# Graph attention layer with residual and layer norm on 8192 rows: who issues the first adjacency strips and x, squares of eight rows, and another order of the three products

## The chip, the cores and the metric

One core of one Trainium2 chip. The metric is the device time of one execution in microseconds (us). The engines are PE (matrix products; PEld is its weight load), DVE (vector), ACT (scalar activations), POOL and SP; SP issues most transfers. Transfers can be issued by SP, ACT and POOL, each into a queue of its own, and all queues are served by the same 16 DMA engines.

## What is computed

```python
in_fts = context @ W_common.T                       # context 8192x512
left  = in_fts @ w_left  + b_left
right = in_fts @ w_right + b_right
logits = left[:, None] + right[None, :]             # 8192x8192
logits = where(logits >= 0, logits, 0.2 * logits)
logits = where(adj <= 0, -inf, logits)              # adj 8192x8192, zeros and ones
x = layernorm(x + relu(softmax(logits, -1) @ x))    # x 8192x256
```

## The kernel before

The kernel first folds the weights: `v_right` and `v_left` are vectors of 512, and right and left are dot products of the context rows with them. The context (16.8 MB) comes in eight chunks of 2 MB on SP's queue (`load_context`, L237); DVE takes the dots (L523). From the dots come two tables of exponentials, packed so that each 32-bit word holds a high and a low half of 16 bits: `tab` for the columns and `arow` for the rows.

The adjacency matrix then comes in 256 strips of 32 rows. A strip is laid over 128 partitions in four quarters: partitions 32q to 32q+31 hold columns 2048q to 2048q+2047 of its 32 rows, so one quarter is one transfer of 32 partitions by 8 KB (`strip_quarter`, L209). There are four strip buffers. ACT turns zeros and ones into a mask (`keep`, L432), DVE selects the table words (`masked`, L672) and transposes them in 32x32 blocks into `T` (`transposed`, L718). Four strips make a group of 128 output rows, and `T` holds two groups. PE multiplies a group with x: for each of 64 blocks of 128 nodes there are three products of 257 columns, high words by high x (L362), low words by high x (L363) and high words by low x (L365). In group 0 the last kind comes behind the others, in a loop of its own (L373).

x lies in `X16` as a high and a low half, scaled by a common power of two. So x must be whole before it can be split: ACT takes sums of squares per partition as x arrives (`square_sums`, L396, in five chunks `XCH` of 16, 16, 16, 8 and 8 rows a partition), DVE and PE make from their maximum the scale (`x_factors`, L601 to L617, result `Fx`), ACT writes the high halves (L401) and DVE and POOL the low ones (L621, L311). A chunk of x comes in four quarters by partitions too (`x_quarter`, L214), in rows of 1 KB: a quarter of 16 rows is 512 KB, one of 8 rows 256 KB. Rows 0 to 31 land in `xs2`, rows 32 to 63 in the half of `T` that group 1 will use.

Before the change SP issues quarters 0 and 1 of strips 0 to 3 and of x, and POOL quarters 2 and 3. Behind its part of x SP issues a block of context for the next left dots (L234, 1 MB in rows of 2 KB) and then strip 4, 5, 6 and 7 (each when the strip that had its buffer is transposed). `spread_left` (L336) is a small product in 32 bits on PE that brings the left values of sixteen strips to all partitions; it needs DVE's L511. After every group the rows are divided, added to x, normalised and stored.

Of the kernel before, what the change touches and what calls it, by code (L numbers as in the profile page):

```python
# [24 lines left out]
def build(nc, x, adj, ctx_in, w_common, w_left, b_left, w_right, b_right, out):  # L25
# [12 lines left out]
    XW = XL  # L38
# [6 lines left out]
    SW = 4  # L45
# [18 lines left out]
    with stack:  # L64
# [74 lines left out]
        square_junk = psum2[:, :, :].rearrange("p b k -> p (b k)")  # L139
# [45 lines left out]
        s_adjp = [sem(f"adj_by_pool_in{b}") for b in range(NB)]  # L185
        s_xq = [sem(f"x_by_pool_in{c}") for c in range(NX)]
# [21 lines left out]
        def strip_quarter(queue, n, q, done=None):  # L208
            queue.dma_start(strip[q * B:(q + 1) * B, n % NB, :],  # L209
                            adj[n * B:(n + 1) * B, q * NQ:(q + 1) * NQ]).then_inc(done or s_adj[n % NB], 16)  # L210

        def x_quarter(queue, c, q, done):
            j0, j1 = XCH[c]
            queue.dma_start(xrows(j0, j1 - j0)[q * B:(q + 1) * B, :, :],  # L214
                            x[q * NQ + j0 * B:q * NQ + j1 * B, :].rearrange("(j p) d -> p j d", p=B)).then_inc(done, 16)

        @block.sync
        def _(sp):
# [32 lines left out]
            for n in range(NB):  # L251
                for q in (0, 1):
                    strip_quarter(sp, n, q)
            sp.wait_ge(s_dot, 2 * CT)
            for c in range(NX):
                for q in (0, 1):
                    x_quarter(sp, c, q, s_x[c])
# [26 lines left out]
        def _(pool):  # L284
# [7 lines left out]
            pool.wait_ge(s_ctx[NCH - 2], 16)  # L292
            pool.wait_ge(s_v, 2)
            for n in range(NB):
                for q in (2, 3):
                    strip_quarter(nc.gpsimd, n, q, s_adjp[n])
            pool.wait_ge(s_dot, 2 * CT)
            for c in range(NX):
                for q in (2, 3):
                    x_quarter(nc.gpsimd, c, q, s_xq[c])  # L300
# [23 lines left out]
        def _(pe):  # L324
# [28 lines left out]
            for g in range(NG):  # L353
# [4 lines left out]
                for i, jb in enumerate(order if g == 0 else range(JB)):  # L358
# [4 lines left out]
                    nc.tensor.matmul(ps[o][:, 0:D + 1], lo, X16[:, jb, 0:D + 1], start=False, stop=False)  # L363
                    if g > 0:
                        m = nc.tensor.matmul(ps[o][:, 0:D + 1], hi, X16[:, jb, XL:XL + D + 1], start=False,  # L365
                                             stop=(i == JB - 1))
# [9 lines left out]
                if g % LB == 1 and g // LB + 1 < NLB:  # L376
                    spread_left(g // LB + 1)

        @block.scalar
        def _(act):  # L380
            act.wait_ge(s_one, 3)
            nc.scalar.activation(warm, zero, ACT.Exp)
            act.wait_ge(s_arg, 2)
# [5 lines left out]

            def square_sums(c):  # L390
                act.wait_ge(s_x[c], 32)
                act.wait_ge(s_xq[c], 32)
                for j in range(XCH[c][0], XCH[c][1], SW):
                    if j >= SW:
                        act.wait_ge(s_ss, j // SW)
                    nc.scalar.activation(square_junk, xrows(j, SW).rearrange("p j d -> p (j d)"), ACT.Square,  # L396
# [30 lines left out]
            def keep(n):  # L427
                s = strip[:, n % NB, :]
                if n < NB:
                    act.wait_ge(s_adjp[n], 32)  # L430
                act.wait_ge(s_adj[n % NB], 64 * (n // NB) + 32)
# [21 lines left out]
            with act.If(general == 0):  # L453
                for n in range(NB):
                    keep(n)
# [21 lines left out]
            with act.Else():  # L477
                for c in range(NX):
                    square_sums(c)
# [12 lines left out]
        def _(dve):  # L492
# [92 lines left out]
            def one_columns():  # L585
                nc.vector.tensor_scalar(X16[:, :, D], F[:, :], FSCALE, None, ALU.mult).then_inc(s_one_col, 1)
                dve.wait_ge(s_one_col, 1)
                nc.vector.scalar_tensor_tensor(out=X16[:, :, XL + D], in0=F[:, :], scalar=FSCALE, in1=X16[:, :, D],
                                               op0=ALU.mult, op1=ALU.subtract).then_inc(s_one_col, 1)

# [224 lines left out]
```

## Time and profile before

| | before |
|---|---|
| time, median of 3 runs | 1499.91 us (1498.17 to 1501.06) |
| the profiled execution | 1500.9 us, of which the span of its instructions 1499.1 us |
| PE busy | 1375.4 us (92%), 12334 matmuls |
| DVE busy | 1304.8 us (87%) |
| ACT busy | 646.4 us (43%) |
| POOL busy | 82.6 us (6%) |
| DMA | 329.59 MB, 220 GB/s over the span |

The span is the time from the first instruction to the last; all instants below are microseconds from its start. A busy share over the whole span averages over stages with different limits, so the stages have to be looked at one by one. Queue q1 is that of the transfers which SP issues, q0 that of POOL's.

### The profile page before, as it was taken

The numbers are of one execution on the slowest core, as the hardware profiler recorded it, in microseconds if no ns is written. First come the engines' busy times: TensorE is split into PE (matmuls) and PEld (weight loads), VectorE is DVE, ScalarE is ACT, GpSimd is POOL, SyncE is SP. The second block draws the span as 40 slices with busy tenths as digits, with TensorE's granted clock in tenths as the row PEclk, the third lists the DMA queues.
The fourth block names the chain that finished last, engine by engine and source line by source line (L and its number), as shares of the span: only waits on it lengthen the run. The fifth ranks groups of instructions, "written<-read, shape, count | busy, mean of one in ns | idle before, by whom it ended". The sixth has DMA issues, their size and how long they took to land.

```text
span 1499.1 us, 28348 instructions
## 1 busy us (share of the span) xinstructions
PE 1375.4 (92%) x12334; PEld 1208.4 (81%) x12334; DVE 1304.8 (87%) x1156; ACT 646.4 (43%) x691; POOL 82.6 (6%) x225
## 2 busy tenths in 40 slices
PE   1007899999999999999999999999999999999998
PEld 0004788888888888888888888888888888888887
DVE  6929999898998989898998989898998999899981
ACT  0158444444544444443544444443544444444431
POOL 0201100000000000000000000000000000000000
PEclk7557999999999999999999999999999999999999
DMA  9993998989989898989889898999889898998860
GB/s 378 285 223 92 230 244 216 240 217 234 227 219 225 212 245 202 240 219 233 223 215 228 215 233 215 232 225 235 221 217 231 214 233 211 234 222 221 208 171 11
DMA packets 83471, 329.59 MB, mean 220 GB/s; under 512 B 19728, under 2 KB 40208, under 8 KB 49552
## 3 DMA queue, kind: packets, MB, share of 16 engines
q1 hardware_dynamic: 81776, 321.47, 84.6%
q0 software_dynamic: 1568, 6.29, 1.7%
q8 instruction: 96, 1.57, 0.5%
q14 instruction: 31, 0.25, 0.1%
HBM read 319.29 MB, written 8.39 MB: 219 GB/s over the span
## 4 chain that ended last, share of the span: by engine, by line
PE 88%; SPq 6%; DVE 3%; DMA 2%; ACT 1%; issue 0%; POOL 0%; POOLq 0%; ACTq 0%; DVEq 0%
PE ps L362 29%; PE ps L363 29%; PE ps L365 29%; SPq L214 4%; DMA T<-in_x_dram 1%; DVE strip L672 1%; SPq L209 1%; DVE X L621 1%; SPq L237 1%; DMA strip<-in_adj_dram 1%; DVE T L718 1%; ACT ps L396 1%; ACT X L401 0%; ACT strip L432 0%; PE pt L336 0%
## 5 line engine op out<-in xcount | busy, mean ns | idle before, releaser
L362 PE MATMUL ps<-X,T 128*128 128x257 f16 x4096 | 1125.9, 275 | 8.7 <-ACT X L401 8.7
L363 PE MATMUL ps<-X,T 128*128 128x257 f16 x4096 | 1125.5, 275 | 0.0
L365 PE MATMUL ps<-X,T 128*128 128x257 f16 x4032 | 1102.3, 273 | 0.0
L432 ACT ACTIVATE strip<-strip 128x2048 f32<-128x2048 f32 x256 | 489.3, 1911 | 502.7 <-DMA strip<-in_adj_dram 502.7
L672 DVE SCALAR_TENSOR_TENSOR strip<-tab,arow,strip 128x2048 f32<-128x2048 f32 x256 | 597.7, 2335 | 56.9 <-ACT strip L432 55.3
L718 DVE STREAM_TRANSPOSE T<-strip 128x2048 f32<-128x2048 f32 x256 | 588.6, 2301 | 59.5 <-PE ps L365 59.4
L362 PEld LDWEIGHTS ps<-X,T 128*128 128x128 f16 x4096 | 402.7, 98 | 69.5 <-ACT X L401 15.8
L363 PEld LDWEIGHTS ps<-X,T 128*128 128x128 f16 x4096 | 402.8, 98 | 50.7
L365 PEld LDWEIGHTS ps<-X,T 128*128 128x128 f16 x4032 | 394.3, 98 | 49.7
L411 ACT ACTIVATE xs<-ps,small 128x256 f32<-128x256 f32 x64 | 30.3, 473 | 140.5 <-DVE small L723 140.5
L317 POOL TENSOR_SCALAR small<-small 128x1 f32<-128x1 f32 x64 | 12.2, 190 | 1270.6 <-ACT xs L419 1270.6
L415 ACT ACTIVATE small<-small 128x1 f32<-128x1 f32 x64 | 13.0, 203 | 121.2 <-DVE xs L728 121.0
L348 PE MATMUL pt<-ident,small 128*1 128x128 f32 x1 | 0.4, 373 | 49.5 <-DVE small L601 49.5
L348 PEld LDWEIGHTS pt<-ident,small 128*1 128x1 f32 x1 | 0.1, 79 | 49.5 <-DVE small L601 49.5
L424 ACT ACTIVATE xs<-xs,small 128x256 f32<-128x256 f32 x64 | 37.5, 586 | 3.6 <-POOL small L321 3.6
L506 DVE SCALAR_TENSOR_TENSOR xs<-xs,vl 128x512 f32<-128x512 f32 x56 | 36.3, 648 | 0.0
L319 POOL TENSOR_TENSOR small<-small 128x1 f32<-128x1 f32 x64 | 35.1, 549 | 5.3
L419 ACT ACTIVATE xs<-xs,small 128x256 f32<-128x256 f32 x64 | 32.6, 509 | 2.1
L723 DVE RECIPROCAL small<-ps 128x1 f32<-128x1 f32 x64 | 8.8, 138 | 27.2 <-PE ps L365 27.2
L728 DVE SCALAR_TENSOR_TENSOR xs<-xs,small 128x256 f32<-128x256 f32 x64 | 29.5, 461 | 1.1 <-ACT xs L411 1.1
L523 DVE SCALAR_TENSOR_TENSOR tab<-T,ps 128x512 f32<-128x512 f32 x32 | 20.9, 727 | 7.8 <-DMA T<-in_L_gnn_context_dram 7.8
L336 PE MATMUL pt<-L,R 128*128 128x16 f32 x32 | 5.1, 234 | 23.5 <-DVE L L511 23.5
(93 smaller groups left out, 222.8 us busy)
## 6 DMA issues: line engine op xcount, KB each, us to landing
strip<-in_adj_dram SPq DMA_DIRECT2D x1016, 256.0 KB, 4.7
xs<-in_L_gnn_context_dram SPq DMA_DIRECT2D x14, 1024.0 KB, 9.8
T<-in_L_gnn_context_dram SPq DMA_DIRECT2D x4, 2048.0 KB, 17.6
X<-in_L_gnn_context_dram SPq DMA_DIRECT2D x4, 2048.0 KB, 34.1
xs<-in_x_dram SPq DMA_DIRECT2D x64, 128.0 KB, 5.2
out_dram<-xs SPq DMA_DIRECT2D x64, 128.0 KB, 5.0
gw<-in_L_gnn_context_dram SPq DMA_DIRECT2D x2, 1024.0 KB, 17.4
xs<-in_x_dram SPq DMA_DIRECT2D x4, 512.0 KB, 48.3
```

What stands on the lines that cost most here:

```text
L214: queue.dma_start(xrows(j0, j1 - j0)[q * B:(q + 1) * B, :, :], x[q * NQ + j0 * B:q * NQ + j1 * B, :].rearrange("(j p) d -> p j d", p=B)).t ...
L319: nc.gpsimd.tensor_tensor(st(5, o), st(4, o), power, ALU.pow).then_inc(s_rstd, 1)
L362: nc.tensor.matmul(ps[o][:, 0:D + 1], hi, X16[:, jb, 0:D + 1], start=(i == 0), stop=False)
L363: nc.tensor.matmul(ps[o][:, 0:D + 1], lo, X16[:, jb, 0:D + 1], start=False, stop=False)
L365: m = nc.tensor.matmul(ps[o][:, 0:D + 1], hi, X16[:, jb, XL:XL + D + 1], start=False, stop=(i == JB - 1))
L411: nc.scalar.activation(y[:, o, :], ps[o % 2][:, 0:D], ACT.Relu, scale=st(0, o)).then_inc(s_y, 1)
L419: nc.scalar.activation(junk_row, y[:, o, :], ACT.Square, bias=st(2, o), accum_out=st(3, o)).then_inc(s_var, 1)
L424: nc.scalar.activation(y[:, o, :], y[:, o, :], ACT.Identity, scale=st(5, o), bias=st(6, o)).then_inc(s_out, 1)
L432: nc.scalar.activation(s, s, ACT.Relu, scale=KEEP).then_inc(s_m, 1)
L506: nc.vector.scalar_tensor_tensor(out=junk, in0=rows[:, q, :], scalar=1.0, in1=vl[:, :], op0=ALU.mult, op1=ALU.mult, accum_out=l4[:, q:q + ...
L672: nc.vector.scalar_tensor_tensor(out=s, in0=tab[:, :], scalar=arow[:, n:n + 1], in1=s, op0=ALU.max, op1=ALU.min).then_inc(s_p, 1)
L718: nc.vector.transpose(T[:, o, :, k * B:(k + 1) * B], strip[:, b, :].rearrange("p (j i) -> p j i", i=B)).then_inc(s_t, 1)
```

## The change

Strips 0 to 3 are issued by SP alone, all four quarters each. x is dealt over SP and ACT: of chunks 0 and 1 SP issues quarters 0 and 3 and ACT quarters 1 and 2; of chunks 2, 3 and 4 SP issues quarter 0 and ACT the other three. ACT issues its first four when context chunk 5 has landed, the three of chunk 2 ahead of `keep(0)`, the three of chunk 3 between `keep(1)` and `keep(2)`, the three of chunk 4 behind `keep(3)`. POOL issues none. The squares are taken over 8 rows at a time and their products go to SBUF (a part of `X` that is free then) and not to PSUM. The column of ones moves from ahead of DVE's wait for the squares into `x_factors`. PE's three products come as high by high, high words by low x, low words by high x, and `spread_left` moves from the end of every fourth group into the middle of the next.

```diff
-    SW = 4
+    SW = 8
@@ SP
             for n in range(NB):
-                for q in (0, 1):
-                    strip_quarter(sp, n, q)
+                load_strip(n)
             sp.wait_ge(s_dot, 2 * CT)
             for c in range(NX):
-                for q in (0, 1):
-                    x_quarter(sp, c, q, s_x[c])
+                for q in (0, 3) if c < 2 else (0,):
+                    x_quarter(sp, c, q)
@@ POOL
-            pool.wait_ge(s_ctx[NCH - 2], 16)
-            pool.wait_ge(s_v, 2)
-            for n in range(NB):
-                for q in (2, 3):
-                    strip_quarter(nc.gpsimd, n, q, s_adjp[n])
-            pool.wait_ge(s_dot, 2 * CT)
-            for c in range(NX):
-                for q in (2, 3):
-                    x_quarter(nc.gpsimd, c, q, s_xq[c])
@@ PE
                     nc.tensor.matmul(ps[o][:, 0:D + 1], hi, X16[:, jb, 0:D + 1], start=(i == 0), stop=False)
-                    nc.tensor.matmul(ps[o][:, 0:D + 1], lo, X16[:, jb, 0:D + 1], start=False, stop=False)
                     if g > 0:
-                        m = nc.tensor.matmul(ps[o][:, 0:D + 1], hi, X16[:, jb, XL:XL + D + 1], start=False,
-                                             stop=(i == JB - 1))
+                        nc.tensor.matmul(ps[o][:, 0:D + 1], hi, X16[:, jb, XL:XL + D + 1], start=False, stop=False)
+                    m = nc.tensor.matmul(ps[o][:, 0:D + 1], lo, X16[:, jb, 0:D + 1], start=False,
+                                         stop=(g > 0 and i == JB - 1))
+                    if i == JB // 4 and g % LB == 2 and g // LB + 1 < NLB:
+                        spread_left(g // LB + 1)
-                if g % LB == 1 and g // LB + 1 < NLB:
-                    spread_left(g // LB + 1)
@@ ACT
+            act.wait_ge(s_ctx[NCH - 3], 16)
+            for c in range(2):
+                for q in (1, 2):
+                    x_quarter(nc.scalar, c, q)
...
+            def rest_of_x(c):
+                for q in (1, 2, 3):
+                    x_quarter(nc.scalar, c, q)
...
-                act.wait_ge(s_x[c], 32)
-                act.wait_ge(s_xq[c], 32)
+                act.wait_ge(s_x[c], 64)
                 for j in range(XCH[c][0], XCH[c][1], SW):
-                    if j >= SW:
-                        act.wait_ge(s_ss, j // SW)
-                    nc.scalar.activation(square_junk, xrows(j, SW).rearrange("p j d -> p (j d)"), ACT.Square,
+                    nc.scalar.activation(Xflat[:, j * XW:j * XW + SW * D], xrows(j, SW).rearrange("p j d -> p (j d)"), ACT.Square,
                                          accum_out=SS[:, j // SW:j // SW + 1]).then_inc(s_ss, 1)
...
-                for n in range(NB):
-                    keep(n)
+                rest_of_x(2)
+                keep(0)
+                keep(1)
+                rest_of_x(3)
+                keep(2)
+                keep(3)
+                rest_of_x(4)
@@ DVE, in x_factors
                 nc.vector.tensor_reduce(ssx, SS[:, :], AX.X, ALU.max).then_inc(s_sc, 1)
+                nc.vector.tensor_scalar(X16[:, :, D], F[:, :], FSCALE, None, ALU.mult).then_inc(s_one_col, 1)
                 dve.wait_ge(s_bc, 2)
                 nc.vector.tensor_reduce(mxc[0:1, :], pt[0:1, P:2 * P], AX.X, ALU.max).then_inc(s_dg, 1)
+                dve.wait_ge(s_one_col, 1)
+                nc.vector.scalar_tensor_tensor(out=X16[:, :, XL + D], in0=F[:, :], scalar=FSCALE, in1=X16[:, :, D],
+                                               op0=ALU.mult, op1=ALU.subtract).then_inc(s_one_col, 1)
```

On SP, from the last of the context transfers to strips 4 to 11, these stood before (`strip<-in_adj_dram` is a strip quarter, `xs` and `T<-in_x_dram` a quarter of x, `gw` the next left rows):

```order
L249 DMA bias<-in_L_gnn_b_left_dram 128x1
L209 DMA strip<-in_adj_dram 32x2048 x8
L214 DMA xs<-in_x_dram 32x16x256 x4
L214 DMA T<-in_x_dram 32x16x256 x2
L214 DMA T<-in_x_dram 32x8x256 x4
L234 DMA gw<-in_L_gnn_context_dram 128x4x512
L209 DMA strip<-in_adj_dram 32x2048 x32
```

and there these stand now:

```order
L246 DMA bias<-in_L_gnn_b_left_dram 128x1
L206 DMA strip<-in_adj_dram 32x2048 x16
L211 DMA xs<-in_x_dram 32x16x256 x4
L211 DMA T<-in_x_dram 32x16x256
L211 DMA T<-in_x_dram 32x8x256 x2
L231 DMA gw<-in_L_gnn_context_dram 128x4x512
L206 DMA strip<-in_adj_dram 32x2048 x32
```

SP's queue has twice the strip quarters and 3.1 MB of x where it had 4.2 MB; what follows x is the same.

On ACT, from its first activation to the first high halves of x, these stood before:

```order
L382 ACTIVATE small<-small 128x1
L384 ACTIVATE E<-E 128x80
L386 ACTIVATE F<-F 128x64
L388 TENSOR_LOAD small
L453 COMPARE_AND_BRANCH
L432 ACTIVATE strip<-strip 128x2048 x4
L396 ACTIVATE ps,SS<-xs 128x1024 x8
L396 ACTIVATE ps,SS<-T 128x1024 x8
L401 ACTIVATE X<-T,Fx 128x256 x13
```

and there these stand now:

```order
L211 DMA xs<-in_x_dram 32x16x256 x4
L375 ACTIVATE E<-E 128x80
L377 ACTIVATE F<-F 128x64
L379 TENSOR_LOAD small
L443 COMPARE_AND_BRANCH
L211 DMA T<-in_x_dram 32x16x256 x3
L422 ACTIVATE strip<-strip 128x2048 x2
L211 DMA T<-in_x_dram 32x8x256 x3
L422 ACTIVATE strip<-strip 128x2048 x2
L211 DMA T<-in_x_dram 32x8x256 x3
L388 ACTIVATE X,SS<-xs 128x2048 x4
L388 ACTIVATE X,SS<-T 128x2048 x4
```

Thirteen transfers, 5.2 MB of x, have come onto ACT, nine of them between the exponentials and the squares; sixteen squares have become eight.

On PE, where group 1 ended and group 2 began, these stood before (L336 is `spread_left`):

```order
L363 MATMUL ps<-X,T 128x257
L365 MATMUL ps<-X,T 128x257
L336 MATMUL pt<-L,R 128x16 [waits left_by_strip_ready]
L362 MATMUL ps<-X,T 128x257 [waits quotient_ready,words_transposed]
L363 MATMUL ps<-X,T 128x257
```

and this stands inside group 2 now (L349 is high by high, L351 high words by low x, L352 low words by high x):

```order
L349 MATMUL ps<-X,T 128x257
L351 MATMUL ps<-X,T 128x257
L352 MATMUL ps<-X,T 128x257
L323 MATMUL pt<-L,R 128x16 [waits left_by_strip_ready]
L349 MATMUL ps<-X,T 128x257
```

The small product has moved 17 blocks into the group, and the high words are now loaded twice in a row.

## Rows read from the trace of the kernel before

**Rows 1.** Page, PE's busy tenths in 40 slices of 37.5 us.

```profile
PE   1007899999999999999999999999999999999998
```

**Rows 2.** Windows: us, busy us of each engine, granted PE clock, DMA share, GB/s.

```profile
181.00:1469.00 1288.00, 1287.85 (x11718) 1144.75 (x11719) 1170.51 (x888) 568.76 (x562) 56.67 (x183) 1.00 0.89 222
```

**Rows 3.** Timeline, ACT: start, us, line, operation [idle before, releaser].

```profile
62.88 0.27 ACT L384 ACTIVATE E<-E 128x80 f32<-128x80 f32 x1 [60.67 <-DVE E L558]
...
74.40 1.91 ACT L432 ACTIVATE strip<-strip 128x2048 f32<-128x2048 f32 x1 [1.97 <-DMA strip<-in_adj_dram]
90.82 1.03 ACT L396 ACTIVATE ps<-xs 128x1024 f32<-128x1024 f32 x1 [14.51 <-DMA xs<-in_x_dram]
...
92.00 1.03 ACT L396 ACTIVATE ps<-xs 128x1024 f32<-128x1024 f32 x1
...
101.44 1.03 ACT L396 ACTIVATE ps<-T 128x1024 f32<-128x1024 f32 x1 [0.76 <-DMA T<-in_x_dram]
...
110.82 0.19 ACT L396 ACTIVATION_READ_ACCUMULATOR ps<-T 128x1 f32 x1
113.55 5.30 ACT L401 ACTIVATE X<-T,Fx 128x256 f16<-128x256 f32 x13 [2.54 <-DVE Fx L617]
118.75 1.90 ACT L432 ACTIVATE strip<-strip 128x2048 f32<-128x2048 f32 x1
```

**Rows 4.** Timeline, DVE, the columns of ones and x_factors.

```profile
84.98 0.26 DVE L586 TENSOR_SCALAR X<-F 128x64 f16<-128x64 f32 x1
85.27 0.43 DVE L588 SCALAR_TENSOR_TENSOR X<-F,X 128x64 f16<-128x64 f32 x1
111.04 0.17 DVE L601 TENSOR_REDUCE small<-SS 128x1 f32<-128x16 f32 x1 [25.35 <-ACT ps L396]
111.68 0.28 DVE L603 TENSOR_REDUCE small<-pt 1x1 f32<-1x128 f32 x1 [0.47 <-PE pt L348]
112.63 0.16 DVE L605 TENSOR_SCALAR small<-pt 128x1 int32<-128x1 int32 x1 [0.67 <-PE pt L350]
```

**Rows 5.** Timeline, POOL and SP: when transfers are issued, how long issuing takes.

```profile
45.26 4.12 POOL L209 DMA_DIRECT2D strip<-in_adj_dram  x8 [43.80 <-DMA X<-in_L_gnn_context_dram]
49.98 28.94 SPq L214
94.73 1.02 SPq L234 DMA_DIRECT2D gw<-in_L_gnn_context_dram  x1
```

**Rows 6.** DMA from 25 to 42 us, context alone.

```profile
DMA packets 496, 7.27 MB, mean 427 GB/s; under 512 B 52, under 2 KB 52, under 8 KB 52
```

**Rows 7.** DMA from 72 to 84 us, x by POOL (q0) beside x by SP (q1).

```profile
DMA packets 1368, 3.13 MB, mean 261 GB/s; under 512 B 108, under 2 KB 771, under 8 KB 1367
q0 software_dynamic: 683, 2.44, 79.4%
q1 hardware_dynamic: 684, 0.68, 25.2%
```

**Rows 8.** DMA from 90 to 99 us, x by SP alone.

```profile
DMA packets 1867, 1.84 MB, mean 204 GB/s; under 512 B 71, under 2 KB 1867, under 8 KB 1867
```

**Rows 9.** DMA from 99 to 104 us, x and the rows of 2 KB.

```profile
DMA packets 695, 0.88 MB, mean 176 GB/s; under 512 B 34, under 2 KB 497, under 8 KB 695
```

**Rows 10.** DMA from 114 to 124 us, strips alone.

```profile
DMA packets 427, 2.30 MB, mean 230 GB/s; under 512 B 146, under 2 KB 146, under 8 KB 146
```

**Rows 11.** Timeline, PE and DVE, from group 1 to group 2.

```profile
181.15 0.40 PE L336 MATMUL pt<-L,R 128*128 128x16 f32 x2 [1.88 <-DVE L L511]
181.39 0.27 PE L362 MATMUL ps<-X,T 128*128 128x257 f16 x1
181.50 0.27 PE L363 MATMUL ps<-X,T 128*128 128x257 f16 x1
181.61 0.27 PE L365 MATMUL ps<-X,T 128*128 128x257 f16 x1
...
180.96 0.13 DVE L511 TENSOR_TENSOR L<-small 128x16 f32<-128x16 f32 x1
```

More of the change, by code:

```diff
@@ L138, in build @@
         ps = [psum2[:, i, :] for i in range(2)]
-        square_junk = psum2[:, :, :].rearrange("p b k -> p (b k)")
         pt = stack.enter_context(nc.psum_tensor("pt", [P, 512], F32))
@@ L184, in build @@
         s_adj = [sem(f"adj_in{b}") for b in range(NB)]
-        s_adjp = [sem(f"adj_by_pool_in{b}") for b in range(NB)]
-        s_xq = [sem(f"x_by_pool_in{c}") for c in range(NX)]
         s_m = sem("mask_or_exponentials_ready")
@@ L206, in build, with strip_quarter, x_quarter @@
         block = stack.enter_context(nc.Block())
-        def strip_quarter(queue, n, q, done=None):
+        def strip_quarter(queue, n, q):
             queue.dma_start(strip[q * B:(q + 1) * B, n % NB, :],
-                            adj[n * B:(n + 1) * B, q * NQ:(q + 1) * NQ]).then_inc(done or s_adj[n % NB], 16)
-        def x_quarter(queue, c, q, done):
+                            adj[n * B:(n + 1) * B, q * NQ:(q + 1) * NQ]).then_inc(s_adj[n % NB], 16)
+        def x_quarter(queue, c, q):
             j0, j1 = XCH[c]
             queue.dma_start(xrows(j0, j1 - j0)[q * B:(q + 1) * B, :, :],
-                            x[q * NQ + j0 * B:q * NQ + j1 * B, :].rearrange("(j p) d -> p j d", p=B)).then_inc(done, 16)
+                            x[q * NQ + j0 * B:q * NQ + j1 * B, :].rearrange("(j p) d -> p j d", p=B)).then_inc(s_x[c], 16)
         @block.sync
@@ L428, in keep @@
                 s = strip[:, n % NB, :]
-                if n < NB:
-                    act.wait_ge(s_adjp[n], 32)
-                act.wait_ge(s_adj[n % NB], 64 * (n // NB) + 32)
+                act.wait_ge(s_adj[n % NB], 64 * (n // NB + 1))
                 nc.scalar.activation(s, s, ACT.Relu, scale=KEEP).then_inc(s_m, 1)
@@ L477, in _ @@
             with act.Else():
+                for c in range(2, NX):
+                    rest_of_x(c)
                 for c in range(NX):
@@ L583, in _ @@
             general = dve.value_load(flag.bitcast(I32)[0:1, 0:1])
[L585 to L589, printed above, removed]
             def second_left_dots():
@@ L593, in second_left_dots @@
                 for q in range(LB):
-                    left_dot(1, q, lctx01, Xflat[:, q % 2 * CIN:(q % 2 + 1) * CIN])
+                    left_dot(1, q, lctx01, Thalf[0][:, q % 2 * CIN:(q % 2 + 1) * CIN])
                     if q < LB - 1:
@@ L685, in chain @@
                     dve.wait_ge(s_gen, n * GEN + step[0])
-                if isinstance(n, int) and n < NB:
-                    dve.wait_ge(s_adjp[n], 32)
-                dve.wait_ge(s_adj[b], use * 64 - 32)
+                dve.wait_ge(s_adj[b], use * 64)
                 chain(nc.vector.scalar_tensor_tensor(out=s, in0=s, scalar=0.0, in1=tab[:, :], op0=ALU.is_le,
@@ L756, in _ @@
                     if n == SG:
-                        one_columns()
                         x_factors()
@@ L774, in _ @@
                 general_tables()
-                one_columns()
                 x_factors()
```

## The prediction

> **What bounds the kernel now.** I read the page's slices first, to find the stage where something can be won or lost. PE is nearly idle in the first three slices, fills up in the next two, and is full to the end [rows 1]. The windows confirm it: from 181 to 1469 us PE is busy 1287.85 of 1288.00 us at the full granted clock [rows 2]. There DVE and ACT have slack, so the time is "when does PE become full" plus a fixed amount of products. A change matters if it moves that start or PE's step from product to product.
>
> So I read the start. ACT waits 14.51 us for the first chunk of x, until 90.82, and has to wait again for the third, until 101.44; its last square's read ends at 111.01 and `Fx` lets the high halves begin at 113.55 [rows 3]. DVE sits idle for 25.35 us before L601 [rows 4]. Behind `Fx` the order of high parts, low parts, masks and transposes is the same as before, so what moves `Fx` moves the rest by as much. What sets `Fx` is therefore the landing of the last x. The last two chunks are 64 packets of 1 KB for each DMA engine in SP's queue; x by SP alone needs 9 us x 16 engines / 1867 packets = 77 ns a packet [rows 8], 4.9 us in all, so the last x lands at about 101.4 + 4.9 = 106.3.
>
> **How the DMA engines share.** The change deals x and strips over queues, so I need the price of a packet and the rule of sharing. From 72 to 84 us POOL's queue moved 683 packets and SP's 684, though POOL's carried 2.44 MB and SP's 0.68 MB [rows 7]. The engines take one packet from each queue in turn, whatever its size. The Trainium skill says so too (DMA: Bandwidth & Descriptors, Queues, rings and completion order): each engine goes round the queues that have work, a packet at a time; by that rule, which the trace bears out, a queue of small packets loses beside one of large packets.
>
> Prices per packet on one engine: context 16 KB, 17 x 16 / 444 = 0.61 us [rows 6]; strip 8 KB, 10 x 16 / 281 = 0.57 us with its completion packets [rows 10], of which I take 0.55 for the large one and leave the small ones at nothing; rows of 2 KB, (80 - 497 x 0.077) / 198 = 0.21 us [rows 9]; x 1 KB, 0.077 us. POOL's x went in packets of about 3.6 KB on average [rows 7], SP's in 1 KB. x by ACT has no row. I take SP's 1 KB and 0.077 us; below, the two queues could go at the 261 GB/s of [rows 7], above at 0.09.
>
> **The change part by part.** *Strips and x.* One engine serves, beside SP's strips 0 to 3 (32 packets), 192 packets of x from SP and 320 from ACT, and then 32 packets of 2 KB and 32 of strips 4 to 7 from SP. A transfer ends with a small completion packet that takes a turn in its queue (71 packets under 512 B in [rows 8] beside 1796 of x), so I count 333 turns for ACT's x and 199 for SP's.
> - ACT starts when context chunk 5 lands. Chunk 6 released POOL at 45.26 [rows 5]; a chunk takes 2.10 MB / 427 GB/s = 4.9 us [rows 6], so 40.3.
> - Beside context chunks 6 and 7: 16 large packets and some 18 small (biases, completions) on SP's side. 9.8 + 34 x 0.077 = 12.4, until 52.7; ACT has had 34 turns.
> - Beside strips 0 to 3: 32 large and 16 completions. 32 x 0.55 + 48 x 0.077 = 21.3, until 74.0; ACT has had 82. The last strip landed for ACT at 74.40 before [rows 3], so the strips themselves are about where they were.
> - x from both: SP's 199 turns, 199 x 2 x 0.077 = 30.6, until 104.6. ACT has had 281; 52 are left, chunk 4's and a little more.
> - Now SP's queue goes on to what stood behind x. Beside the 2 KB rows: 32 x 0.21 + 33 x 0.077 = 9.3, until 113.9; 19 left.
> - Beside strips 4 and 5: 19 turns against 12.7 large packets, 12.7 x 0.55 + 19 x 0.077 = 8.4, until 122.3.
>
> Before, the rows behind x could not overtake it, since SP's own part of x was the last. Now ACT's part is the last, and each of its 1 KB packets waits for one of up to 8 KB.
>
> The same working on the kernel before gives: context to about 48, 32 strip packets to 66, POOL's x, 74 turns of 12 x 16 / 683 = 0.281 us [rows 7], to 87, SP's remaining 192 turns to 102. The last x really landed at about 106.3, some 4 us later (landing, and a slow beginning of the stage). I add 4: the last x lands at 126.3. Two bounds for that term are 2 and 5.
>
> *Squares.* A square of 4 rows takes 1.18 us from start to start; twice the width costs as much more as a mask of 2048 against a square of 1024, 1.91 - 1.03 = 0.88 [rows 3]. So 2.06 for 8 rows, and 16.5 for all instead of 18.9. All but the last are hidden now: it ends at 126.3 + 2.1 = 128.4, against 111.0. **+17.4 us**. No row shows a square written to SBUF; the mask's 1.91 us already goes from SBUF to SBUF, so I take it as it is.
>
> *Issuing by ACT.* An issue that finds room takes about 1.0 us; one that does not holds its engine, 28.94 us for one of x on SP [rows 5]. ACT's first four stand ahead of the exponentials of 62.88 [rows 3]; about three quarters fit ahead, so the fourth is let go near 53, in time. The three of chunk 2 are held until some 130 of ACT's turns are done, at about 81. So `keep(0)` comes at 81 instead of 63, and the other masks at 83, 90 and 92. DVE ends group 0's strips at about 103 instead of 85. It isn't needed before `Fx`, now about 131: that wait covers it with 28 us to spare. Without cover each us would count. This stops ACT, not the transfers, whose queue stays full. Strips 4 to 7, queued behind DVE's transposes, are issued from about 90 on, in time to overtake. They land by about 134; `keep(4)` wants its strip at 118.75 + 17.4 = 136.2 [rows 3].
>
> *Column of ones.* 0.26 and 0.43 us of DVE move behind L601, into its waits of 0.47 and 0.67 for PE [rows 4]: nothing; without cover, 0.7.
>
> *spread_left.* PE waited 1.88 us for L511 before group 2, but group 2's last transpose ended only as L511 began, at 180.96, and PE's first product came at 181.39 [rows 11]. Now it can start right then: **-0.4 us**. Later ones had no wait: 1287.85 of 1288 [rows 2].
>
> *Order of products.* The step is 0.11 us from L362 to L363, where only the weights change, and to L365, where both do [rows 11]. The same weights twice in a row has no row. If a repeated load saved all but the 257 columns at 2.4 GHz, 107.1 ns, 4032 products would win 2.9 ns each, 11.7 us; nothing excludes a small loss. I take 0, since the step didn't depend on what changed.
>
> *POOL* is freed of ten microseconds in which nothing else waited.
>
> Sum against the profiled execution: 1500.9 + 17.4 - 0.4 = 1517.9. That execution is 1.0 above the median of the runs, so 1516.9, say **1517**. Its own range, with 0.07 to 0.09 for a packet of the two queues (-3 and +5) and the landing term (-2 and +1), is 1511 to 1523.
>
> **The rivals.** *Only bytes count.* The strips behind x don't get ahead, since the queues of SP and ACT share by bytes, or ACT's is served first. The Trainium skill's rule that issuing from several engines saves only issue time, because all run on the same 16 engines and interleave (same page, Issuing engines are not separate DMA queues), would read so. In numbers of rows: 40.3 + 9.8 + 17.6 + 512 x 0.077 = 107.1, + 4, + 2.1 = 113.2: +2.2 us, 1501.7 by the median. Against it stand the equal packet counts [rows 7].
>
> *Faster: two queues fill the engines.* SP and POOL together moved 261 GB/s, SP alone 204 [rows 7, 8]. If SP's and ACT's x do that, and ACT's isn't overtaken, 8.39 MB take 32.1 us from 67.5: 99.6, + 4, + 2.1 = 105.7, so -5.3 and -0.4: 1494.2. It decides from a last landing before 106.3 (3 us gained: last square's end at 108.4). Against it: 261 came with packets of 3.6 KB in one queue.
>
> *Completions take no turn.* Then ACT has 16, 48 and 240 of 320 packets by 101.1, and 80 left go beside 2 KB rows (to 110.3) and all of strips 4 to 7 (to 130.4), the last 16 to 131.6; + 4 + 2.1 = 137.7, +26.3: 1526.
>
> **How the numbers follow.** What a measurement can tell here is 0.2%, 3 us. The forecast has 0.58, the late rival 0.13, bytes alone 0.15, the faster one 0.12, and 0.02 is for anything else. Slower by over 0.2%: 0.58 + 0.13 and 0.04 of the bytes case; within: 0.11 of it and a little; faster: 0.13. The range of 8 in 10 runs from 1500, which leaves the faster case out, to 1527, which takes the late one in.
>
> **What would show it.** The last square should start near 126 with a wait for x, and L601 near 128 (before 111.04). In the DMA windows from 106 to 120 packets of 1 KB and of 8 KB should share two queues in equal numbers. ACT's issues of chunk 2 should last over 10 us together and `keep(0)` begin after 75. PE should have no wait at `spread_left` and a step of 0.11 us. The prediction is wrong if the last square begins before 112, or if PE's step changes.

## The result, and the profile after

The changed kernel takes 1512.74 us (median of 4 runs, 1509.74 to 1515.36) against 1500.05 for the kernel before in runs beside it (4 runs, 1498.17 to 1501.06). The ratio is 1.0088, with a 95% interval from 1.0072 to 1.0103: slower by 0.9%, clear of noise. Its profiled execution has a span of 1510.4 us, 11.3 more than the 1499.1 before.

The page's slices of the kernel after, in tenths:

```profile
PE   1006899999999999999999999999999999999998
PEclk7556999999999999999999999999999999999999
```

PE fills up in the same slices and is full behind them [rows 1]. So the time is again in the start. ACT's timeline there (start, duration, engine, line, operation, and in brackets the idle time ahead with what ended it):

```profile
39.87 9.55 ACTq L211 DMA_DIRECT2D xs<-in_x_dram  x4
62.22 0.27 ACT L375 ACTIVATE E<-E 128x80 f32<-128x80 f32 x1 [60.00 <-DVE E L555]
62.99 13.12 ACTq L211 DMA_DIRECT2D T<-in_x_dram  x3
76.17 1.91 ACT L422 ACTIVATE strip<-strip 128x2048 f32<-128x2048 f32 x1 [13.54 <-issue]
...
104.48 1.90 ACT L388 ACTIVATE X<-T 128x2048 f32<-128x2048 f32 x1
118.16 1.91 ACT L388 ACTIVATE X<-T 128x2048 f32<-128x2048 f32 x1 [11.69 <-DMA T<-in_x_dram]
122.69 5.30 ACT L393 ACTIVATE X<-T,Fx 128x256 f16<-128x256 f32 x13 [2.53 <-DVE Fx L612]
```

The issues of chunk 2 hold ACT for 13.12 us, so `keep(0)` begins at 76.17 instead of 62.88. That costs nothing yet. What costs is the last square: it waits 11.69 us for the last chunk of x, and the high halves begin at 122.69, 9.14 us later than in [rows 3]. DVE shows how little the late masks matter:

```profile
95.21 4.49 DVE L711 STREAM_TRANSPOSE T<-strip 128x2048 f32<-128x2048 f32 x2
...
120.19 0.16 DVE L592 TENSOR_REDUCE small<-SS 128x1 f32<-128x8 f32 x1 [20.50 <-ACT X L388]
```

It ends group 0's strips at 99.7, and then still stands idle for 20.50 us [rows 4]. Now the transfers. The DMA windows from 78 to 92, 100 to 104 and 106 to 118 us (q10 is ACT's queue, q1 SP's; packets, MB, share of 16 engines):

```profile
DMA packets 3139, 3.12 MB, mean 223 GB/s; under 512 B 96, under 2 KB 3139, under 8 KB 3139
q10 hardware_dynamic: 1570, 1.56, 57.2%
q1 hardware_dynamic: 1569, 1.56, 55.0%
...
DMA packets 726, 1.20 MB, mean 300 GB/s; under 512 B 39, under 2 KB 387, under 8 KB 702
q1 hardware_dynamic: 364, 0.85, 76.5%
q10 hardware_dynamic: 362, 0.35, 33.5%
...
DMA packets 864, 3.05 MB, mean 254 GB/s; under 512 B 197, under 2 KB 528, under 8 KB 535
q1 hardware_dynamic: 501, 2.71, 90.4%
q10 hardware_dynamic: 363, 0.34, 13.1%
```

In the first, both queues carry x, packet for packet. In the second SP's queue has come to the left rows and the first of strip 4 (0.85 MB in 364 packets), and ACT's still gets a turn for each of SP's. In the third, ACT's last 0.34 MB share the engines with 2.71 MB of SP's, nearly all of it strips 4 and up: the transfers that nobody waits for yet have overtaken the one for which the kernel waits. ACT's queue runs empty in that window. While it is full, from 106 to 110 us, the counts are again equal:

```profile
DMA packets 320, 1.01 MB, mean 251 GB/s; under 512 B 66, under 2 KB 210, under 8 KB 217
q1 hardware_dynamic: 161, 0.86, 88.4%
q10 hardware_dynamic: 159, 0.15, 17.7%
```

Of these 320 packets, 144 are ACT's 1 KB of x and 110 are SP's of 2 and 8 KB; the two queues come out even only with the 66 small packets of under 512 B counted in. So the small packets that end a transfer take a turn too.

PE's timeline between groups 1 and 2:

```profile
186.47 0.27 PE L352 MATMUL ps<-X,T 128*128 128x257 f16 x1
190.32 0.32 PE L349 MATMUL ps<-X,T 128*128 128x257 f16 x1 [3.57 <-DVE T L711]
190.44 0.41 PE L351 MATMUL ps<-X,T 128*128 128x257 f16 x1
190.65 0.42 PE L352 MATMUL ps<-X,T 128*128 128x257 f16 x1
190.86 0.42 PE L349 MATMUL ps<-X,T 128*128 128x257 f16 x1
```

Group 2 begins at 190.32, 8.93 us later than in [rows 11]: 9.14 of `Fx`, less 0.2 to 0.3 of `spread_left`. From there to the end it is 1510.4 - 190.32 = 1320.1 us, before 1499.1 - 181.39 = 1317.7. That is 2.4 us which are not in the start of x. The rows name a part: the step is 0.21 us, not 0.11. Windows of PE (duration; busy and count for PE, PEld, DVE, ACT, POOL; granted clock, DMA share, GB/s), from 191 to 200 and then to 1450 us:

```profile
191.00:200.00 9.00, 9.00 (x72) 7.46 (x71) 8.96 (x8) 4.30 (x3) 0.00 (x0) 0.84 0.97 237
...
200.00:1450.00 1250.00, 1250.00 (x11376) 1112.53 (x11375) 1138.35 (x867) 554.86 (x550) 55.77 (x180) 1.00 0.89 224
```

The same windows before have 85 products at clock 1.00, and 11377 at 1.00:

```profile
191.00:200.00 9.00, 9.00 (x85) 7.99 (x83) 8.83 (x8) 3.22 (x6) 0.94 (x3) 1.00 1.05 284
...
200.00:1450.00 1250.00, 1250.00 (x11377) 1111.08 (x11375) 1137.83 (x861) 557.47 (x547) 54.80 (x177) 1.00 0.90 224
```

So the new order of products changed nothing in 1250 us, and a short stretch at half clock behind group 1 lost some 13 to 16 steps of 0.11 us.

### The profile page after: what moved, and what is told of

It reads as the page before. It is cut to its first block, busy times and chain, and to the rows that moved or that the text cites. A ratio compares the mean times of both kernels' runs of the same rounds, so it can differ in the third digit from the quotient of the medians.

```text
span 1510.4 us, 28322 instructions
## 1 busy us (share of the span) xinstructions
PE 1377.4 (91%) x12334; PEld 1209.4 (80%) x12334; DVE 1304.9 (86%) x1156; ACT 642.7 (43%) x675; POOL 72.4 (5%) x207
## 4 chain that ended last, share of the span: by engine, by line
PE 87%; DVE 5%; DMA 4%; ACTq 1%; ACT 1%; issue 0%; SPq 0%; POOL 0%; POOLq 0%; DVEq 0%
PE ps L349 29%; PE ps L351 29%; PE ps L352 29%; DVE tab L520 2%; DMA T<-in_x_dram 2%; ACTq L211 1%; DMA T<-in_L_gnn_context_dram 1%; DVE strip L667 1%; DVE X L616 1%; DVE T L711 1%; DMA strip<-in_adj_dram 1%; ACT strip L422 1%; ACT X L393 0%; DVE tab L503 0%; ACT X L388 0%
## 5 line engine op out<-in xcount | busy, mean ns | idle before, releaser
L349 PE MATMUL ps<-X,T 128*128 128x257 f16 x4096 | 1125.6, 275 | 10.7 <-ACT X L393 7.1
L352 PE MATMUL ps<-X,T 128*128 128x257 f16 x4096 | 1125.5, 275 | 0.0
L351 PE MATMUL ps<-X,T 128*128 128x257 f16 x4032 | 1101.6, 273 | 0.0
L349 PEld LDWEIGHTS ps<-X,T 128*128 128x128 f16 x4096 | 403.1, 98 | 73.7 <-ACT X L393 17.1
L352 PEld LDWEIGHTS ps<-X,T 128*128 128x128 f16 x4096 | 403.2, 98 | 50.3
L351 PEld LDWEIGHTS ps<-X,T 128*128 128x128 f16 x4032 | 394.8, 98 | 48.9
L416 ACT ACTIVATE xs<-xs,small 128x256 f32<-128x256 f32 x64 | 37.5, 586 | 3.6 <-POOL small L308 3.6
```

The costliest lines, as they stand in the source:

```text
L349: nc.tensor.matmul(ps[o][:, 0:D + 1], hi, X16[:, jb, 0:D + 1], start=(i == 0), stop=False)
L352: m = nc.tensor.matmul(ps[o][:, 0:D + 1], lo, X16[:, jb, 0:D + 1], start=False, stop=(g > 0 and i == JB - 1))
L416: nc.scalar.activation(y[:, o, :], y[:, o, :], ACT.Identity, scale=st(5, o), bias=st(6, o)).then_inc(s_out, 1)
```

## The experiments

The theory: an engine takes one packet of each queue in turn; after the change ACT's queue ends last, and each of its packets waits for a packet of what stood behind x in SP's queue. Rivals: ACT's held issues or its squares in SBUF cost the time; or the order of products does. Ratios are to the kernel before on the same chip, with 95% intervals; the experiments ran on several chips, so ratios compare better than times. Times of rows are of the one profiled execution of each kernel. Diffs are cut to the lines that tell.

**1. The overtaking taken away.** SP lets the left rows go only when x is whole. An edit of the kernel after:

```diff
             for c in range(NX):
                 for q in (0, 3) if c < 2 else (0,):
                     x_quarter(sp, c, q)
+            for c in range(NX):
+                sp.wait_ge(s_x[c], 64)
             sp.wait_ge(s_ld, LB)
             load_left_rows(1)
```

> The changed kernel, but SP waits until all of x has landed before it issues the next left rows and strips 4 to 7. Theory A (the loss is ACT's last part of x, which what stands behind x in SP's queue overtakes packet by packet): ACT's rest goes alone, about 52 packets at 0.08 us behind 100 us, so the last x lands near 107, the last square ends near 109, and the time falls from 1512.7 to about 1501 (1499 to 1504). Rival B (x is slower on two queues of 1 KB packets as a whole, whatever follows it): the last x stays at 113 or later and the time at 1508 or more. Rival C (ACT, held by its issues, delays masks and squares): no change, 1511 to 1514.

Measured: 1500.77 us, 0.9993 [0.9984, 1.0002], as theory A had it. All of the loss is gone, with ACT's issues and the squares as after. ACT's timeline:

```profile
94.13 1.91 ACT L390 ACTIVATE X<-xs 128x2048 f32<-128x2048 f32 x1 [3.12 <-issue]
...
107.39 1.89 ACT L390 ACTIVATE X<-T 128x2048 f32<-128x2048 f32 x1
111.90 5.30 ACT L395 ACTIVATE X<-T,Fx 128x256 f16<-128x256 f32 x13 [2.53 <-DVE Fx L614]
```

The squares run back to back from 94.13: now ACT, held by its own issues until then, bounds the start, not x. So the held issues have a price once x is in time, but after the change they had none.

**2. The queues end together.** Chunks 2 to 4 dealt two and two, no wait added:

```diff
-                for q in (0, 3) if c < 2 else (0,):
+                for q in (0, 3):
                     x_quarter(sp, c, q)
...
-                for q in (1, 2, 3):
+                for q in (1, 2):
                     x_quarter(nc.scalar, c, q)
```

> The changed kernel, but of chunks 2 to 4 SP issues quarters 0 and 3 and ACT quarters 1 and 2, so SP's own part of x is the last again, with no added wait. Theory A: the last x lands near 106 to 108, 1500 to 1503. Rival B: 1508 or more. Rival C: ACT issues 10 transfers instead of 13 and is held a little less; the time falls by 1 to 3 us only.

Measured: 1499.74 us, 0.9985 [0.9976, 0.9994], just under theory A's 1500 to 1503; high halves from 111.16. The three quarters that moved from ACT to SP are the whole loss. Its DMA window from 78 to 92 us is nearly that of the kernel after (230 GB/s against 223), so the engines didn't work better; they worked on other packets:

```profile
DMA packets 3261, 3.22 MB, mean 230 GB/s; under 512 B 118, under 2 KB 3261, under 8 KB 3261
q10 hardware_dynamic: 1632, 1.61, 56.3%
q1 hardware_dynamic: 1629, 1.61, 56.1%
```

**3. The transfers alone**, in the kernel before: strips and x dealt as after, the masks' order with `rest_of_x` as after; squares of 4 rows, products and `spread_left` as before. SP's part of the edit:

```diff
                 for n in range(NB):
-                for q in (0, 1):
+                for q in (0, 2, 1, 3):
                     strip_quarter(sp, n, q)
...
-                for q in (0, 1):
+                for q in (0, 3) if c < 2 else (0,):
                     x_quarter(sp, c, q, s_x[c])
```

> The kernel before with only the transfers dealt as in the change (squares of 4 rows, products and small product as before). Theory A: the whole loss is here. The last chunk's two squares of 4 rows cost 2.4 us behind the last landing where one of 8 rows cost 2.0, so 1513 (1511 to 1515). Rival D (part of the loss is in PE's products or in the small product in the middle of a group): clearly under 1511.

**4. All but the transfers**: the kernel after, with the strips and x dealt over SP and POOL as before. SP's part of the edit:

```diff
-                load_strip(n)
+                for q in (0, 1):
+                    strip_quarter(sp, n, q)
...
-                for q in (0, 3) if c < 2 else (0,):
+                for q in (0, 1):
                     x_quarter(sp, c, q)
```

> The changed kernel with the transfers of before (strips and x by SP and POOL), so squares of 8 rows, the order of products, the small product and the column of ones alone. Theory A: the last x lands at about 106.5 as before and one square of 1.9 us follows: the last square ends near 109 instead of 111.0, 1498 (1497 to 1500). Rival D: the products cost something, 1501 or more.

Measured: the transfers alone 1511.35 us, 1.0060 [1.0043, 1.0076]; all the rest 1499.55, 0.9985 [0.9976, 0.9994]. The loss is in the transfers, and squares, column of ones, `spread_left` and products together give 1 to 4 us back. Both came out within their forecasts by theory A (1511 to 1515 and 1497 to 1500). The two don't add up to 1.0088: 1.0060 x 0.9985 is 1.0045. In its profiled execution the third kernel began its high halves even later than the kernel after, at 124.25, and its span is 1511.6, so I don't see a second mechanism in it; the difference of 6 us between product and measurement is more than the intervals allow, and stays open.

**5. One queue more for ACT**, the dose of experiment 2 the other way: ACT carries all four quarters of chunks 2 to 4.

```diff
-                for q in (0, 3) if c < 2 else (0,):
+                for q in (0, 3) if c < 2 else ():
                     x_quarter(sp, c, q)
...
-                for q in (1, 2, 3):
+                for q in (0, 1, 2, 3):
                     x_quarter(nc.scalar, c, q)
```

> The changed kernel with the suspected cost made larger: of chunks 2 to 4 ACT issues all four quarters and SP none. Theory A: about 180 of ACT's packets an engine are still out when SP's part of x ends, they share turns with the left rows and all of strips 4 to 7, and the last x lands some 6 us later than in the change, near 124: 1518 (1515 to 1522). Rival B (packets of 1 KB as such): the same as the change, 1511 to 1514.

Measured: 1519.25 us, 1.0128 [1.0108, 1.0148], inside theory A's range. ACT has two, three and four of four quarters in experiments 2, after and here, and the high halves begin at 111.16, 122.69 and 130.54:

```profile
126.00 1.91 ACT L388 ACTIVATE X<-T 128x2048 f32<-128x2048 f32 x1 [8.71 <-DMA T<-in_x_dram]
```

**6. x by POOL alone**, to see whether POOL's larger packets (some 3.6 KB, [rows 7]) make a queue of x fast. Strips 0 to 3 by SP, which waits for x ahead of the left rows:

```diff
+            pool.wait_ge(s_dot, 2 * CT)
+            for c in range(NX):
+                for q in (0, 2, 1, 3):
+                    x_quarter(nc.gpsimd, c, q)
```

> Squares, products and small product as in the change; strips 0 to 3 by SP, all of x by POOL, SP waits until x has landed before it issues the next left rows and strips 4 to 7. If a turn is a packet and POOL's packets of x are about 4 KB, x takes about 128 turns of 0.2 to 0.25 us an engine, strips 17.6 us: the last x lands near 99 instead of 106.5, the last square ends near 101, and the time is about 1491 (1488 to 1495), under both kernels. Against it: if all DMA goes at 205 GB/s whoever issues it, no gain over e4, 1498 to 1500.

**7. The same without SP's wait:**

```diff
                 load_strip(n)
-            for c in range(NX):
-                sp.wait_ge(s_x[c], 64)
             sp.wait_ge(s_ld, LB)
```

> e5 without SP's wait. Theory A: POOL's last packets of x now share turns with the left rows and strips 4 and 5, but there are four times fewer of them than of ACT's: the last x lands 3 to 6 us later than in e5, 1494 to 1497. If a queue of larger packets isn't overtaken, as e5.

Measured: 1499.08 us, 0.9992 [0.9983, 1.0001] with the wait, and 1519.04, 1.0127 [1.0106, 1.0147] without it. I missed both: the first is what "against it" said (1498 to 1500), the second is over 20 us beyond the forecast. With the wait, POOL's queue alone from 78 to 92 us:

```profile
DMA packets 851, 3.11 MB, mean 222 GB/s; under 512 B 103, under 2 KB 103, under 8 KB 839
q0 software_dynamic: 829, 3.02, 100.1%
```

Packets of 3.6 KB for 14 x 16 / 829 = 0.27 us are no faster than 1 KB for 0.077 [rows 8]. Without the wait, SP had nothing but strips ahead of the left rows. The left rows (issued at 44.26, ahead of x in POOL's queue) and strips 4 to 7 (issued from 78.23 on) ran beside x:

```profile
78.23 19.21 SPq L208 DMA_DIRECT2D strip<-in_adj_dram  x16
...
127.42 1.91 ACT L384 ACTIVATE X<-T 128x2048 f32<-128x2048 f32 x1 [2.32 <-DMA T<-in_x_dram]
```

These are 5.2 MB of others ahead of x, at 230 GB/s some 23 us, and the high halves come 131.95 - 110.40 = 21.6 us later. I had read the overtaking as an affair of small packets. It isn't: what got ahead was everything that the other queue was given before x ended, one packet for each of POOL's (609 against 612 from 78 to 95 us). And without ACT's issues the loss is the same, which takes the last ground from the rival that ACT's held issues cost the time.

**8. The halves.** Experiment 2 with SP on quarters 0 and 1 (partitions 0 to 63) and ACT on 2 and 3. The diff is against experiment 2, and its second part stands in two places, for chunks 0 and 1 and for the rest:

```diff
-                for q in (0, 3):
+                for q in (0, 1):
                     x_quarter(sp, c, q)
...
-                for q in (1, 2):
+                for q in (2, 3):
                     x_quarter(nc.scalar, c, q)
```

> e2 with the quarters dealt by halves of the partitions: SP issues quarters 0 and 1 of x and ACT 2 and 3 (in e2: 0 and 3, 1 and 2). Theory E (two queues go faster when one writes partitions 0 to 63 and the other 64 to 127, as SP and POOL did before at 261 GB/s from 72 to 84 us, against 223 to 230 of SP and ACT): x goes at 250 GB/s or more, the last x lands some 4 us earlier than in e2, about 1496 (1494 to 1498). Rival F (the queues' rate doesn't depend on where they write): as e2, 1498.5 to 1501, and 225 to 230 GB/s between 78 and 92 us.

Measured: 1492.98 us, 0.9951 [0.9938, 0.9965]: faster than both kernels, and a little more than theory E asked for. The window from 78 to 92, and ACT's timeline:

```profile
DMA packets 4504, 4.42 MB, mean 316 GB/s; under 512 B 188, under 2 KB 4504, under 8 KB 4504
...
93.53 1.91 ACT L388 ACTIVATE X<-T 128x2048 f32<-128x2048 f32 x1 [3.49 <-DMA T<-in_x_dram]
...
103.75 5.30 ACT L393 ACTIVATE X<-T,Fx 128x256 f16<-128x256 f32 x13 [2.53 <-DVE Fx L612]
```

The same bytes in packets of the same size go at 316 GB/s instead of 230. The edit changes only which quarters are in flight together. Counting the 1 KB packets along each queue of experiment 2, SP's quarters 3, 0 and 3 went from 74.8 to 89.1 us and ACT's 2, 1 and 2 from 73.5 to 87.9: both queues wrote to partitions of one half at a time. Here each writes to a half of its own. Within the kernel after the rate moved with it only in part: 259 GB/s from 90 to 92.5 us (quarter 0 beside 3), 219 from 93 to 95 (0 beside 1), but 227 from 95.3 to 97 (0 beside 2).

**9. The halves taken from SP and POOL**, in the kernel of experiment 4: SP 0 and 2, POOL 1 and 3, for strips and x (shown for the strips):

```diff
-                for q in (0, 1):
+                for q in (0, 2):
                     strip_quarter(sp, n, q)
...
-                for q in (2, 3):
+                for q in (1, 3):
                     strip_quarter(nc.gpsimd, n, q, s_adjp[n])
```

> e4 with SP issuing quarters 0 and 2 and POOL 1 and 3 of strips 0 to 3 and of x (in e4: 0 and 1, 2 and 3). Theory E: the rate from 60 to 75 us falls from 260 to about 235 GB/s, x lands 4 to 5 us later, about 1503. Rival F: as e4, 1498.5 to 1500.5.

Measured: 1500.46 us, 0.9996 [0.9985, 1.0008]. That overlaps with experiment 4 (0.9976 to 0.9994) and is rival F's time, not theory E's 1503, so in time it settles nothing. The rates do tell something. From 72 to 84 us, with x on both queues, this kernel moved

```profile
DMA packets 1182, 2.72 MB, mean 227 GB/s; under 512 B 92, under 2 KB 660, under 8 KB 1182
```

where the kernel before, which deals x and strips as experiment 4 does, moved 261 [rows 7] and experiment 4 itself 262. That is the effect of the halves a second time, with POOL's packets of 3.6 KB beside SP's of 1 KB. The time doesn't show it, as x's end here is SP's part alone, and that went faster: 225 GB/s from 90 to 99 us against 204 [rows 8]. From 55 to 75 us, with strips and x mixed, this kernel moved 237 GB/s, the kernel before 253 and experiment 4 265. The profiled execution of experiment 4 is the fastest of its eleven (1494.79 us), so its 265 is not typical.

**10. Strips by halves too**: experiment 8, and quarters 2 and 3 of strips 0 to 3 by ACT ahead of its x.

```diff
 -                load_strip(n)
+                for q in (0, 1):
+                    strip_quarter(sp, n, q)
...
             act.wait_ge(s_ctx[NCH - 3], 16)
+            act.wait_ge(s_v, 2)
+            for n in range(NB):
+                for q in (2, 3):
+                    strip_quarter(nc.scalar, n, q)
```

> Even deal by halves as before it (SP quarters 0 and 1 of x, ACT 2 and 3), and now strips 0 to 3 as well: quarters 0 and 1 by SP, 2 and 3 by ACT ahead of its x. Theory (one transfer's 32 or 64 partitions don't keep 16 engines busy, two queues on different halves do): from 55 to 75 us more than the 255 GB/s of e8; at 300 the 8.4 MB of strips take 4 to 5 us less, high parts from about 99 instead of 103.75, and 1488 to 1490. Rival (8 KB packets already fill the engines): 255 GB/s as before and 1493. Other rival: ACT's more numerous issues hold it past the exponentials and the masks come later than x; then its first squares start late by its own issues and it is as e1, 1500.

Measured: 1491.4 us, 0.9954 [0.9937, 0.9971], not told apart from experiment 8 by its interval, and over the 1488 to 1490 of the theory. From 55 to 75 us it moved 259 GB/s, experiment 8 255; x from 78 to 92 went at 343, the two queues full to the end:

```profile
55.00:75.00 20.00, 0.95 (x3) 0.57 (x3) 10.60 (x37) 1.09 (x3) 0.00 (x0) 0.50 1.05 259
78.00:92.00 14.00, 0.00 (x0) 0.00 (x0) 14.00 (x8) 12.64 (x12) 0.00 (x0) 0.50 1.10 343
```

Whether two queues of strips go faster by halves this run does not answer, because they hardly ran together. ACT's strips were issued from 39.69 and met SP's context, and then its small packets. From 52 to 58 us:

```profile
DMA packets 395, 1.21 MB, mean 202 GB/s; under 512 B 248, under 2 KB 256, under 8 KB 256
q10 hardware_dynamic: 201, 1.06, 85.1%
q1 hardware_dynamic: 194, 0.16, 15.6%
```

SP's 194 packets are nearly all of under 512 B (the biases, one number a partition, and the ends of transfers), each taking a turn beside one of ACT's 8 KB. SP's own strips began at 58, when ACT had 2 of its 16 packets an engine left. The only other figures for strips on two queues are those of SP and POOL from 52 to 58 us: 247 GB/s in the kernel before (a half each), 243 in experiment 9 (one half), and 282 in the untypical execution of experiment 4. They leave it open.

ACT bounds most of that start: held until 67.23, it computes nearly without a wait from 74.33 to the last square.

**11. The gap filled**: the kernel after, with products that nobody reads behind group 1.

```diff
                 m.then_inc(s_mm, 1)
+                if g == 1:
+                    for _ in range(30):
+                        nc.tensor.matmul(pt[:, 264:512], X16[:, 0, 0:128], X16[:, 0, 0:248], start=True, stop=True)
```

> The kernel after, and behind group 1's products 30 more products of 248 columns on operands that lie ready, into unused columns of pt; nothing reads them. They fill PE's 3.6 us gap before group 2 (186.7 to 190.3), and the results are those of the kernel after. Theory (the gap is what let the clock fall): the granted clock stays full from 191 to 194 us, 27 matmuls there instead of 17, and the time falls by 16 steps x 0.105 = 1.7 us against the kernel after, 1511.0 or a ratio of about 1.0076. Rival (the clock falls for another reason, or the 2 us are elsewhere): half clock in that stretch all the same, or full clock and 1512.7.

**12. The same in the kernel of experiment 10.**

> The kernel of e11 with the 30 idle products of e10 behind group 1. Theory of the clock: 1.7 us less than e11, if e11 has the gap over 3.6 us and the half clock behind it. Rival: as e11.

Measured: 1511.02 us, 1.0086 [1.0068, 1.0105], and 1491.7, 0.9956 [0.9941, 0.9971]: neither differs from its kernel without the filling. The clock did as expected, 31 products from 191 to 194 us at 1.00, where the kernel after has 17. But the 30 products were in the way, and the half clock had been elsewhere. PE with the 30 products, and in group 1 before them (window 163 to 166):

```profile
184.74 3.34 PE L367 MATMUL pt<-X 128*128 128x248 f16 x30
187.92 0.27 PE L349 MATMUL ps<-X,T 128*128 128x257 f16 x1
...
231.20 0.29 PE L349 MATMUL ps<-X,T 128*128 128x257 f16 x1 [0.74 <-DVE T L714]
...
163.00:166.00 3.00, 3.00 (x16) 2.11 (x14) 1.68 (x3) 1.83 (x1) 0.00 (x0) 0.50 1.05 246
```

In this execution group 1 ended later (at 184.74, 65.6 us behind the start of the high halves at 119.18; in the kernel after 64.1), and group 2 began at 187.92, 1.1 us behind its transposes (ready at 186.8); then group 3 waited 0.74 us for its own. It ended later because its half clock fell in group 1, with 16 products in 3 us, as in the kernel before. Without the filling its wait for the transposes would have been 2.1 us (184.74 to 186.8), and after such waits other kernels came back at full clock (below). So the full clock from 191 to 194 us can't be put down to the filling. And experiment 10's kernel had no half clock behind group 2's start to begin with, so experiment 12 had nothing to win. The expectation of 1.7 us is not shown by these two.

## Why the prediction was right in kind and too large

Forecast 1517, measured 1512.7; of +17.4 us at `Fx`, 9.1 came. That the time came as near as 4.3 us is in part luck: the landing was put 8.1 us too late, and 2.4 us behind group 2's start were left out. Step by step:

- **The mechanism** was right: engines go round the queues packet by packet, ACT's part of x ends last, and left rows and strips 4 to 7 get ahead of it. Shown by experiments 1, 2, 5 and 7 together and by the equal counts. ACT's issues began at 39.87 (40.3 foretold), and the counts of both queues were equal to one packet in 1570.
- **The term "last x lands at 126.3"** was mis-sized: the last square began at 118.2, 8.1 us sooner. Along the way the errors went both ways. (a) SP's queue came to strip 4 at about 105 (the engines crossed between 102 and 107), not at 113.9. Of these 9 us, some 3 are the start of x on both queues, put at 74.0: strips 0 to 3 were over by 72 (the window from 72 to 74 has 420 of 423 packets under 2 KB). 2.4 are the price of x: a packet of the two queues cost 14 x 16 / 3139 = 0.071 us, not 0.077, over 199 pairs. 3.4 are the rows of 2 KB: one with one of x cost 4 x 16 / 364 = 0.176 us, so about 0.10 for the 2 KB and not 0.21, over 32 packets; I had its price from a single stretch by subtraction [rows 9]. (b) From there ACT had 404 packets left, 25 an engine and not 19, and they took until 117, 12 us and not 8.4: 3.6 too little. (c) I had taken 4 us of landing from a difference that my own model left in the kernel before. From 116 to 118 only 6 packets of ACT's queue moved, and the square began at 118.2, so it was 1 to 2 us: some 2.8 too much.
- **The square of 8 rows** took 1.89 us from start to start, not 2.06.
- **Held issues**: `keep(0)` at 76.17, not 81; group 0's strips done at 99.7, not 103. No price, as foretold, while x is late; experiment 1 shows ACT as the bound once it isn't.
- **Column of ones** at nothing: ACT's idle time ahead of the first high half is 2.54 us before [rows 3] and 2.53 after.
- **`spread_left`**: product behind transpose 0.13 us instead of 0.43, so -0.3 of the -0.4.
- **Order of products** at 0: 11376 against 11377 in 1250 us. The bound of -11.7 us is excluded, and so is a loss.
- **Left out of the sum**: 2.4 us behind group 2's start, which the half clock there would explain in the main. They are told below.
- **The range** of the working, given as 1511 to 1523, is 1512 to 1523 by its own terms (1516.9 less 5, and plus 6).
- **The rivals.** Bytes alone is excluded by the equal counts and by 1512.7. Completions without turns put the last square's end at 137.7, 26.7 us later, far from 9.1, and the counts from 106 to 110 us, which are equal only with the small packets, speak against it; no experiment took the small packets away. The faster rival (two queues fill the engines) was wrong for this deal, with 223 GB/s from 78 to 92 us, but not for every deal: by halves it was 316. In the deal of the change SP's quarter 0 goes beside ACT's 1, 2 and 3, and ACT's part was overtaken.

## What to carry to other kernels

When one load is dealt over two queues, make them end together, and ask what stands behind it in the queue that ends first: all of that goes ahead of the rest, packet by packet, and a wait for the load in the issuing engine (experiment 1) or an even deal (experiment 2) gives all of it back, 12 to 13 us by the medians. Deal so that the transfers in flight together write to different halves of the partitions (experiment 8, 0.5% under the kernel before); that is shown for packets of 1 and 3.6 KB, not for the strips' 8 KB. And expect a later start to cost a little more or less than its own length: 16 steps at half clock lay under a wait in the kernel before, and in the open after the change.

## What the runs showed of the hardware

**Halves of the partitions.** Two queues with 1 KB packets moved 230 GB/s when both wrote to the same half at a time, and 316 and 343 when each wrote to its own, in experiments 8 and 10 from 78 to 92 us. SP and POOL moved 261 GB/s with a half each and 227 with one half, from 72 to 84 us. For packets of 8 KB nothing is settled.

The Trainium skill (SBUF — State Buffer, Door 1: The DMA port swizzle) has partitions 0 to 63 on one set of eight ports and 64 to 127 on the other, which would explain it; no trace here shows the ports. It also says that two transfers to the two halves serialize, and that only one transfer over all 128 partitions can hit all sixteen ports (same page, "Can I just issue two DMAs to hit both halves?"). Against that stand the two queues of experiment 8, with transfers over 32 partitions each, at 316 GB/s where one half at a time gave 230.

**The clock behind a wait.** PE at full clock at the end of group 1, then idle for group 2's transposes, came back at half clock (1.2 instead of 2.4 GHz) in these kernels: after (idle 3.57 us), experiments 2 (3.94), 3 (3.74), 5 (3.59), 6 (3.38) and 8 (3.50). It came back at full clock in before (1.88), experiments 1 (2.27), 4 (2.12), 7 (1.36), 9 (2.12) and 10 (2.27). The span less the start of the high halves is 1387.1 to 1387.7 us in the first six, mean 1387.4, and 1385.0 to 1386.4 in the others, mean 1385.7. The 1.7 us between them are 16 steps that took 0.21 us and not 0.11. The waits differ because in the kernel before PE's stretch at half clock falls in group 1 (156 to 160 us, clock 0.57); group 1 ends later by it, and the wait for DVE that follows is shorter by as much. So it is in the other five that came back at full clock, while the first six ran group 1 at full clock. The length of the wait alone is not the rule: that stretch followed a wait of 2.41 us, while experiment 6 had one of 2.43 in the same place and no half clock behind it. That the clock is the cause of the 1.7 us is read from one execution each of twelve kernels, not shown: the experiment that was to show it (11) had its half clock in group 1 and brought costs of its own. The remaining 0.7 of the 2.4 us is within what these spans differ in.
